# Attention output taken from the spread value rows with zero-padded output weights, instead of from repacked rows

## The diff under test

The numerators are no longer packed through DRAM. The output projection reads `on` itself, with its 16 rows of denominators for each head between the numerators, against weights laid out in the same way with zeros at those rows. It contracts four groups of 128 rows instead of two. `on` gets a second buffer. The reciprocals are spread over all 32 rows of a head and over four groups (four transfers of 32 x 2048 elements instead of eight of 16 x 1024), and GpSimd multiplies 128 x 2048 elements instead of 128 x 1024. The output weights are loaded and quantised in a scratch region, and 16 DMAs started on GpSimd spread them over `wo1` and `wo2`, which are set to zero before.

```diff
--- before.py
+++ after.py
@@ -180,7 +180,7 @@
         for n in ("wq1", "wk1", "wv1", "wq2"):
             squares.append((place("raw_" + n, [P, 2, D], F32, at[0]), place(n, [P, 2, D], F32R)))
         wq1, wk1, wv1, wq2 = (w for _, w in squares)
-        wo1, wo2 = (place(n, [P, 2, D], F32) for n in ("wo1", "wo2"))
+        wo1, wo2 = (place(n, [P, NG, D], F32) for n in ("wo1", "wo2"))
         rowc = place("rowc", [P, 5, D], F32)
         lng = place("lng", [P, 6, 2], F32)
         ff1b = place("ff1b", [P, 2 * FF // P], F32)
@@ -233,7 +233,7 @@
         ut = place("ut", [P, BC, NQ], F32, R1)
         bt = place("bt", [P, NQ], F32)
         R3 = region(13312)
-        rk, rv = (place(n, [P, 2, D], F32, R3 + 2048 * i) for i, n in enumerate(("rk", "rv")))
+        rk, rv, *ro = (place(n, [P, 2, D], F32, R3 + 2048 * i) for i, n in enumerate(("rk", "rv", "ro0", "ro1")))
         qtmp = place("qtmp", [P, 1024], F32, R3 + 8192)
         vst = place("vst", [P, KT, D], F32, R3)
         su_q, su_k, su_v, su_o = ([place(f"su_{n}{z}", [P, 2, 2, w], F32, (R4, R1)[z] + o) for z in range(2)]
@@ -247,8 +247,8 @@
         vg = [place(f"vg{p}", [P, KT, G, 2 * DH1], F32) for p in range(2)]
         vc = place("vc", [P, KT, G * DH1], F32)
         pe1 = place("pe1", [P, 8, NQ], F32)
-        on = place("on", [P, NG, NQ], F32)
-        onp, rB = place("onp", [P, 2, NQ], F32), place("rB", [P, 2, NQ], F32)
+        on = [place(f"on{p}", [P, NG, NQ], F32) for p in range(2)]
+        rB = place("rB", [P, NG, NQ], F32)
         den, rdn = place("den", [P, G * NG * NQ // P], F32), place("rdn", [P, G * NG * NQ // P], F32)
         xres = [place(f"xres{b}", [P, QT, D], F32) for b in range(NB)]
         xn = place("xn", [P, QT, D], F32)
@@ -268,20 +268,19 @@
         values_x = dram("values_x", (NB, P, KT, D), F32)
         residual = dram("residual", (NB, P, QT, D), F32)
         parked, parked2 = dram("parked", (4, P, FF), F32), dram("parked2", (P, 2 * FF), F32)
-        on_d = dram("on_d", (2 * NB, NG, G, DH1, NQ), F32)
         den_d, rden_d = dram("den_d", (2 * NB, G, NG * NQ), F32), dram("rden_d", (2 * NB, G, NG * NQ), F32)
 
         ps = ctx.enter_context(nc.psum_tensor("ps", [P, 8, 512], F32))
 
         names = """settled su_evac su_mm consts_loaded w_loaded a_stored0 a_stored1 su_loaded0 su_loaded1
-            ident_ready pool_step range_part range_done quant_done pads_ready rows_ready
+            ident_ready pool_step range_part range_done quant_done wo_loaded pads_ready rows_ready
             raw_loaded cn_loaded cn_ready xt_loaded x_loaded a_loaded0 a_loaded1 ctx_hi ctx_lo ctx_mask keys_ready
             w_full w_free m_ready qk_done exp_done pv_done u_done b_added p_split sum_mm rec_done b_moved ut_done o0_done
             dve_head consts_stored w_parked v_mm v_evac kp_done k_hi k_r k_mid k_lo kx_stored ky_stored vx_stored xr_ready xr_stored
             b_open xr_back0 xr_back1 xr_back2 xr_back3 w_back ones_ready dve_step pool_b
             side_full x_hi x_lo norm_ready bias_added hi_done mid_done lo_done
             w1_full c_free m1_ready m1_full m1_rows qk1_done exp1_done pv1_done pv_free vg_ready vc_loaded
-            on_stored onp_loaded den_stored den_loaded rec1_done rden_stored rb_loaded on_ready gelu_done out_stored""".split()
+            den_stored den_loaded rec1_done rden_stored rb_loaded on_ready gelu_done out_stored""".split()
         s = {n: sem(n) for n in names}
         side_free = [sem(f"side_free{i}") for i in range(8)]
         ks_loaded = [sem(f"ks_loaded{i}") for i in range(KSLOTS)]
@@ -294,7 +293,7 @@
             return w[:].rearrange("p k n -> p (k n)")
 
 
-        weights = [*(flat(raw) for raw, _ in squares), flat(wo1), flat(wo2),
+        weights = [*(flat(raw) for raw, _ in squares), flat(ro[0]), flat(ro[1]),
                    rk[:, 0, :], rk[0:DB, 1, :], rv[:, 0, :], rv[0:DB, 1, :], *(raw[:] for raw, _ in ff1), flat(w2)]
         STEP = (0, 1, 2, 3, 4, 5, 6, 6, 8, 8, 15, 15, 15, 15, 14)
         STEP_FF1 = 15
@@ -367,7 +366,7 @@
 
             def load_l1_weights():
 
-                for dst, src in (*zip((raw for raw, _ in squares), ("q1", "k1", "v1", "q2")), (wo1, "o1"), (wo2, "o2"),
+                for dst, src in (*zip((raw for raw, _ in squares), ("q1", "k1", "v1", "q2")), (ro[0], "o1"), (ro[1], "o2"),
                                  (w2, "ff2")):
                     sp.dma_start(dst[:], t[src].rearrange("(k p) n -> p k n", p=P)).then_inc(s["w_loaded"], 16)
                 for i, (raw, _) in enumerate(ff1):
@@ -544,35 +543,20 @@
             def denominators(a):
 
                 sp.wait_ge(s["pv_free"], NG * (a + 1))
-                sp.dma_start(den_d[a], on[DH1::2 * DH1, :, :].rearrange("h g n -> h (g n)")) \
+                sp.dma_start(den_d[a], on[a % 2][DH1::2 * DH1, :, :].rearrange("h g n -> h (g n)")) \
                   .then_inc(s["den_stored"], 16)
-                for i in range(G):
-                    sp.dma_start(on_d[a][:, i].rearrange("g r n -> r g n"), on[span(2 * DH1 * i, DH1), :, :]) \
-                      .then_inc(s["on_stored"], 16)
                 sp.wait_ge(s["den_stored"], 16 * (a + 1))
                 sp.dma_start(den[:], den_d[a].rearrange("h (p n) -> (h p) n", n=G * NG * NQ // P)) \
                   .then_inc(s["den_loaded"], 16)
 
-            def pack(a):
-
-                if a:
-                    b, st = (a - 1) % NB, "bc"[(a - 1) // NB]
-                    sp.wait_ge(s["side_full"], SIDE_INDEX[b, f"{st}.o1"] + 1)
-                sp.wait_ge(s["on_stored"], 16 * G * (a + 1))
-                sp.dma_start(onp[:], on_d[a].rearrange("(k e) h r n -> (e h r) k n", e=2)).then_inc(s["onp_loaded"], 16)
-
             def reciprocals(a):
-                if a:
-                    sp.wait_ge(s["on_ready"], a)
                 sp.wait_ge(s["rec1_done"], a + 1)
                 sp.dma_start(rden_d[a].rearrange("h (p n) -> (h p) n", n=G * NG * NQ // P), rdn[:]) \
                   .then_inc(s["rden_stored"], 16)
                 sp.wait_ge(s["rden_stored"], 16 * (a + 1))
-                for e in range(2):
-                    for h in range(G):
-                        src = rden_d[a][h:h + 1, :].rearrange("o (k e n) -> o e k n", e=2, n=NQ)[:, e]
-                        sp.dma_start(rB[span(DH1 * (G * e + h), DH1), :, :], src.to_broadcast((DH1, 2, NQ))) \
-                          .then_inc(s["rb_loaded"], 16)
+                for h in range(G):
+                    sp.dma_start(rB[span(2 * DH1 * h, 2 * DH1), :, :].rearrange("p g n -> p (g n)"),
+                                 rden_d[a][h:h + 1, :].to_broadcast((2 * DH1, NG * NQ))).then_inc(s["rb_loaded"], 16)
 
             def store_output(b):
 
@@ -599,13 +583,11 @@
                         if DEN_AT[a] == now:
                             denominators(a)
                         if REC_AT[a] == now:
-                            pack(a)
                             reciprocals(a)
                     for b in range(NB):
                         if PLACE[b, "c.y1"] + 2 == now:
                             store_output(b)
             denominators(2 * NB - 1)
-            pack(2 * NB - 1)
             reciprocals(2 * NB - 1)
             for b in range(NB):
                 if PLACE[b, "c.y1"] + 2 > first_place(NU - 1) + KT - 1:
@@ -667,6 +649,8 @@
             split_mask(rawB0)
             split_keys(0, cn0)
             pool.wait_ge(s["keys_ready"], 3)
+            pool.memset(wo1[:], 0.0)
+            then(pool.memset(wo2[:], 0.0))
 
             pool.wait_ge(s["w_loaded"], 16 * 15)
             pool.wait_ge(s["consts_loaded"], 16 * 7)
@@ -698,6 +682,13 @@
                     then(pool.tensor_tensor(part, part, q, ALU.add))
                     if i == 14:
                         then(pool.tensor_scalar(part, part, scale(STEP_FF1), None, ALU.mult))
+                if i == 5:
+
+                    for raw, dst in zip(ro, (wo1, wo2)):
+                        for h in range(G):
+                            for odd in range(2):
+                                pool.dma_start(dst[span(32 * h, DH1), odd::2, :],
+                                               raw[span(64 * odd + DH1 * h, DH1), :, :]).then_inc(s["wo_loaded"], 16)
 
             for raw, a, b2 in ((rk, wkA, wkB2), (rv, wvA, wvB2)):
                 then(pool.tensor_copy(a[:], raw[:, 0, :]))
@@ -707,6 +698,7 @@
                 then(pool.tensor_tensor(fold[:, i:i + 1], scale(cq), scale(ck), ALU.mult))
             then(pool.tensor_scalar(fold[:], fold[:], DH1 ** -0.5, None, ALU.mult))
             then(pool.tensor_scalar(ff1b[:, 0:FC], ff1b[:, 0:FC], qd[:, 1, STEP_FF1:STEP_FF1 + 1], None, ALU.mult))
+            pool.wait_ge(s["wo_loaded"], 16 * 16)
             pool.drain().then_inc(s["quant_done"], 1)
             pool.wait_ge(s["w_parked"], 80)
             then(pool.memset(cnS[:, KT - 1, :], 0.0))
@@ -749,9 +741,8 @@
                     .then_inc(s["bias_added"], 1)
 
             def normalise(a):
```

(20 more changed lines are left out.)

## The program it belongs to

```python
# layer 0: 8 heads of 256, queries x (4 x 512 x 256), keys ctx_768 (4 x 1601 x 192)
x = layernorm(softmax(x Wq (ctx Wk)^T / sqrt(256)) (ctx Wv) Wo + x) * gamma + beta
# layer 1: 16 heads of 16; every weight goes through an 8-bit fake quantisation first
x = cross_attn(layernorm(x, ln1), layernorm(x, ln1), q1, k1, v1, o1, o1_b) + x     # 512 keys
x = cross_attn(layernorm(x, ln2), context, q2, k2, v2, o2, o2_b) + x               # 1601 keys
x = geglu_ff(layernorm(x, ln3), ff1, ff1_b, ff2, ff2_b) + x

def cross_attn(x, ctx, qw, kw, vw, ow, ob):
    q = linear(x, qw).reshape(Bq, Nq, H, DH)
    k = linear(ctx, kw).reshape(Bq, Nk, H, DH)
    v = linear(ctx, vw).reshape(Bq, Nk, H, DH)
    sim = jnp.einsum('bihd,bjhd->bhij', q, k) * DH ** (-0.5)
    attn = jax.nn.softmax(sim, axis=-1)
    out = jnp.einsum('bhij,bjhd->bihd', attn, v).reshape(Bq, Nq, D)
    return linear(out, ow, ob)
```

## The kernel as it stood

| | |
|---|---|
| device time, median of 3 | 2925.21 us (2924.18 to 2929.56) |
| the profiled execution: its time, its span | 2925.21 us, 2923.5 us |
| PE busy | 2604.7 us (89%) |
| PE weight loads busy | 1586.8 us (54%) |
| DVE busy | 2103.1 us (72%) |
| ACT busy | 1294.9 us (44%) |
| POOL busy | 288.2 us (10%) |
| DMA queue 1, share of 16 engines | 19.5% |
| chain that ended last | PE 72%, DVE 16%, DMA 3%, SPq 3%, issue 3%, ACT 3% |

### Its profile

How to read it: one execution, slowest core, us unless ns; L and a number is a source line. 1 busy time by engine, 2 the same in 40 slices (tenths; PEclk the granted TensorE clock), 3 DMA queues, 4 the chain that set the end, 5 groups by cost and what they waited for, 6 DMA issues and landing times.

```text
span 2923.5 us, 36027 instructions
## 1 busy us (share of the span) xinstructions
PE 2604.7 (89%) x11964; PEld 1586.8 (54%) x11964; DVE 2103.1 (72%) x3834; ACT 1294.9 (44%) x2304; POOL 288.2 (10%) x166
## 2 busy tenths in 40 slices
PE   4699998999989999899998377878899999999888
PEld 3577876787768777777776122222322324324326
DVE  3798877888777887678884777657787766766733
ACT  0133333333333333333333155654667665665671
POOL 2694002000020000200000100000000000000000
PEclk7799999999999999999999588987999999999999
DMA  8000303001030010200002423322413122212101
GB/s 260 11 8 10 139 12 116 8 4 41 11 113 7 7 41 11 94 26 7 4 1 101 153 79 102 102 75 83 108 54 87 33 64 63 52 45 63 48 1 38
DMA packets 133513, 166.59 MB, mean 57 GB/s; under 512 B 40921, under 2 KB 102109, under 8 KB 133089
## 3 DMA queue, kind: packets, MB, share of 16 engines
q1 hardware_dynamic: 133376, 164.84, 19.5%
HBM read 104.51 MB, written 64.75 MB: 58 GB/s over the span
## 4 chain that ended last, share of the span: by engine, by line
PE 72%; DVE 16%; DMA 3%; SPq 3%; issue 3%; ACT 3%; DVEq 0%; POOL 0%; ACTq 0%; POOLq 0%
PE ps L1116 7%; PE ps L1090 7%; PE ps L1132 6%; DVE nmp L1688 4%; PE ps L893 3%; PE ps L847 3%; PE ps L878 3%; PE ps L882 3%; PE ps L894 3%; PE ps L880 3%; PE ps L895 3%; PE ps L879 3%; PE ps L881 3%; PE ps L897 3%; PE ps L896 3%; DVE nm L1688 3%
## 5 line engine op out<-in xcount | busy, mean ns | idle before, releaser
L1324 ACT ACTIVATE pe<-ps 128x512 f32<-128x512 f32 x1088 | 585.8, 600 | 334.7 <-PE ps L1132 332.1
L1688 DVE TENSOR_REDUCE nmp<-ps 128x1 f32<-128x401 f32 x1024 | 511.1, 567 | 215.4 <-PE ps L1090 214.6
L1192 ACT ACTIVATE pt<-ps 128x512 f32<-128x512 f32 x416 | 248.8, 598 | 876.2 <-PE ps L882 819.3
L1090 PE MATMUL ps<-ks,qs 96*128 96x401 bf16 (+1 forms) x1280 | 434.9, 371 | 111.2 <-DMA ks<-stack_k 38.5
L1132 PE MATMUL ps<-qs,ks 104*128 104x512 bf16 x1088 | 418.0, 397 | 40.8 <-ACT pe L1324 38.7
L1483 DVE TENSOR_TENSOR acc<-acc,pt 128x512 f32<-128x512 f32 x384 | 272.9, 711 | 209.1 <-ACT ph L1193 201.7
L1090 PEld LDWEIGHTS ps<-ks,qs 96*128 96x128 bf16 x1280 | 126.9, 100 | 400.7 <-DVE nmp L1688 203.0
L1485 DVE TENSOR_TENSOR pl<-pt,ph 128x512 fp32r<-128x512 f32 x416 | 290.3, 698 | 0.0
L1425 DVE TENSOR_REDUCE nmp<-ps 128x1 f32<-128x402 f32 x512 | 271.4, 567 | 26.3 <-PE ps L823 25.8
L1132 PEld LDWEIGHTS ps<-qs,ks 104*128 104x128 bf16 x1088 | 105.3, 100 | 271.6 <-ACT pe L1324 173.1
L1193 ACT ACTIVATE ph<-ps 128x512 fp32r<-128x512 f32 x416 | 246.3, 592 | 0.0
(11 more groups left out here) (221 smaller groups left out, 3969.4 us busy)
## 6 DMA issues: line engine op xcount, KB each, us to landing
ks<-stack_kx SPq DMA_DIRECT2D x64, 364.0 KB, 5.2
stack_kx<-stk SPq DMA_DIRECT2D x48, 416.0 KB
abuf<-scr_a SPq DMA_DIRECT2D x32, 256.0 KB, 2.6
ks<-stack_k SPq DMA_DIRECT2D x64, 112.0 KB, 3.5
vc<-values_x SPq DMA_DIRECT2D x16, 416.0 KB, 5.9
stack_q<-stg SPq DMA_DIRECT2D x48, 128.0 KB
stack_k<-stg SPq DMA_DIRECT2D x48, 128.0 KB
qs<-stack_q SPq DMA_DIRECT2D x16, 384.0 KB, 4.3
```

The source lines that it names most:

```text
L1090: pe.matmul(bank(CHUNK_BANKS[slot % CHUNK_DEPTH], kn), qs[0:MROW, u % QSLOTS, i, span(P * q, P)], ks[0:MROW, key_slot(u, i), span(k0, kn)] ...
L1324: sc.activation(pe1[:, n % 8, :], ps[:, SCORE_BANKS[n % SCORE_DEPTH], :], ACT.Exp) \
L1688: dve.tensor_reduce(dst, ps[:, o, 0:m], AX.X, ALU.max, negate=True).then_inc(s["c_free"], 1)
```

## Forecast, written ahead of the run

The prediction took TensorE to set the pace where the change acts: 17 (cross stage and tail) + 11 (self stage) + 3 (GpSimd stalls) - 6 (SyncE's queue) = 25 us slower, so 2950 us, range 2934 to 2962.

## On the chip

Slower: a run takes 0.92% more time than it did.

| | before | after |
|---|---|---|
| device time, median of 4 each | 2926.74 us | 2953.39 us (2949.30 to 2962.76) |
| ratio, with its 95% interval | | 1.0092 (1.0075 to 1.0109), slower |
| span of the profiled execution | 2923.5 us | 2953.7 us |
| PE busy | 2604.7 us | 2633.2 us |
| DVE busy | 2103.1 us | 2106.9 us |

A forecast was written before the change was run, and what follows sets the result against it.

The forecast's parts named there:

- the main term: Output projections on TensorE: matmuls double from 128 to 256, zero rows paid in full; 17 plus 11 us slower.
- the ten halves of the cross stage and the tail: Half projections there: eight more matmuls each, the step having grown by 1.8 us; about 17 us added.
- the six of the self stage: Half projections partly at lower clock: about 2.2 us each, 13 us, some 2 perhaps hidden in waits for VectorE.
- The stalls for GpSimd: GpSimd's multiplication doubles from 2.36 to about 4.7 us, ending just when needed; 3 us over the last four uses.
- The relief of SyncE's queue: Self stage: fewer transfers let next unit's keys and queries load earlier; 2 us for each of three attentions, 6 us saved.
- The rival that this relief hides all of the added matmuls: Self stage: SyncE's queue holds it, earlier loads hide the added matmuls; about 2915 us; chance of over 0.2% faster 0.06.
- the tail gains: Wide stores and repacking: said to run beside the units and give back little else; no term in the sum.
- the setup costs: Spreading the output weights at the start: said to lie behind layer 0; no term in the sum.

## Afterwards

### Why the prediction was right

The prediction was 2950 us, 25 more than before, and 2953.4 was measured, 27 more. The sign, the main term and the size were right. Two smaller terms, which it put at nothing, were missed, with opposite signs.

**The main cause: twice the matmuls, on the engine that sets the pace.** The prediction said that the contraction over four groups instead of two is paid in full, whatever the rows hold, because TensorE runs the projections in its program order between the steps of the attention. With two groups of matmuls on a tile of zeros added to the kernel before, and nothing else changed, it took 2952.5 us against 2925.8 (ratio 1.009): the whole slowdown. With everything else of the change kept but only two of the four groups multiplied, it took 2924.3 against 2925.8 (ratio 1.000). An instruction on weights and one on zeros took 379 ns alike, and eight more in a step lengthened it by 1.73 us. The Trainium skill says so of short contractions, in "TensorE: Matmul & The Clock Gate", section "Why this matters for your kernels": a single matmul with a contraction of 32 takes as long as one of 128. The traces agree: in layer 0 a matmul that contracts 67 rows takes 396 ns on average, and one that contracts 128 rows takes 392. From the page of the kernel before:

```profile
L882 PE MATMUL ps<-qbm,cBm 67*128 67x512 f32 x416 | 164.7, 396 | 0.0
L881 PE MATMUL ps<-qb,cB 128*128 128x512 f32 x416 | 163.0, 392 | 0.0
```

**The size of that term.** The output projections run in 16 halves. Predicted were 17 us for the ten halves of the cross stage and the tail, and 11 for the six of the self stage (13, less 2 hidden in waits). Measured, with the matmuls alone added, were 19.2 and 8.6. The step in the cross stage grew from 4.81 to 6.54 us, 1.73 for eight instructions, where 1.8 had been taken from the step before. In the self stage a half grew by 1.8 us on average (the six took 16.3 us together before and 26.8 with the matmuls added), where 2.2 had been guessed for a lower clock. Of these 10.5 us, 8.6 lengthened the stage.

**The stalls for GpSimd.** The prediction allowed 3 us for waits on GpSimd's multiplication, doubled to 4.7 us and just in time. It took 4.52, and ahead of the half projection that the prediction looked at it was done 1.75 us before its reader began. It had started 6.3 us before that reader, where the shorter one had started 4.7 us before it: the four transfers of reciprocals are issued in 1.7 us where eight took 3.6. TensorE waited for it once, in the tail, for 1.3 us.

**The relief of SyncE's queue.** The prediction took 6 us off in the self stage, because SyncE issues fewer transfers and the next unit's keys and queries stand in the same queue. TensorE's waits for queries before, with the matmuls alone added, with everything but the added matmuls, and after the full change (us in total, times, longest):

```profile
PE ps L1090 <- DMA qs<-stack_q: 17.2, 8, 3.6
PE ps L1092 <- DMA qs<-stack_q: 12.6, 7, 4.4
PE ps L1081 <- DMA qs<-stack_q: 13.8, 6, 3.9
PE ps L1081 <- DMA qs<-stack_q: 11.6, 5, 4.0
```

With everything but the added matmuls the waits fell by 3.4 us and the self stage took 3.8 us less. The mechanism is likely there, but smaller, and no run has the shorter queue alone. The added matmuls alone also shorten these waits, by 4.6 us, as TensorE comes later to them. So the two effects seem to compete for the same waits: with the matmuls added the full change's self stage is only 0.5 us shorter than that of the matmuls alone, which single executions cannot tell from nothing. The 6 us were too much. The rival that this relief hides all of the added matmuls and makes the kernel faster, at about 2915 us, is refuted by the measured time: the waits for queries were 17.2 us in all, and in the cross stage, where 15.9 us arose, TensorE waits for no transfer.

**Missed: the tail gains.** The prediction said that the stores and the repacking ran beside the units and gave back little else. In the tail they gave back more. The load of the denominators stood behind the four stores of numerators, and the reciprocals began 3.3 us after its issue; without the stores it took 1.6. VectorE waits for it ahead of feed-forward work that frees TensorE's banks, so TensorE waited 3.97 us before and 1.07 after. And the granted clock was lower behind the wait. The two windows below begin with the same work, the 12 feed-forward matmuls behind that wait, in the kernel before and then after (us, busy time of PE, PEld, DVE, ACT, POOL with instructions, granted clock, DMA share, GB/s):

```profile
2858.00:2866.00 8.00, 5.85 (x14) 4.21 (x15) 4.66 (x7) 0.00 (x0) 0.00 (x0) 0.57 0.44 127
```

```profile
2888.00:2894.00 6.00, 4.50 (x19) 3.52 (x20) 4.01 (x6) 0.00 (x0) 0.00 (x0) 1.00 0.67 150
```

Before, the granted clock behind that wait is 0.57 of full, so mostly the lower level of 1.2 GHz, and a matmul of this work took 0.63 us; after, it is 1.00, that is 2.4 GHz, and it took 0.39. From the start of the last matmul ahead of the wait to the start of the twelfth behind it, the three kernels with the stores (before, matmuls alone, spreading alone) took 9.2 us each, and the three without them 4.1 to 4.2. That is 5 us gained, less 1.3 us of the new wait for GpSimd. So the tail became 2.1 us shorter although its projections take 3.5 us more. About 1.6 us of this is chance: soon after a later wait of 3.74 us in the tail the clock fell for a while before and not after, and VectorE's wait for these matmuls was 9.70 us before and 8.11 after.

**Missed: the setup costs.** The prediction said that the spreading of the output weights over their padded layout lies behind layer 0, and gave it no cost. Added alone to the kernel before, it cost about 6 us (2931.7 against 2925.8, ratio 1.0021, interval 1.0009 to 1.0033). After the change its last transfer is issued at 152.1 us, and GpSimd comes to the wait for it at 266.7 us, so nothing waits for it; it costs by what it does to its neighbours. All six traces agree on where: between the same two VectorE operations, at 216.9 and 271.4 us in the kernel before, 54.5 us pass before and 54.5 with the matmuls alone, but 59.9 after the change, 60.5 with everything but the added matmuls, 60.0 with the spreading alone and 59.7 with its transfers moved. After the change, GpSimd and VectorE in layer 0:

```profile
233.31 2.69 POOL L681 TENSOR_TENSOR qtmp<-qtmp,w 128x1024 f32<-128x1024 f32 x1
...
233.87 2.68 DVE L1475 TENSOR_TENSOR acc<-acc,pt 128x512 f32<-128x512 f32 x1
...
236.08 2.67 POOL L682 TENSOR_TENSOR w<-w,qtmp 128x1024 f32<-128x1024 f32 x1
...
236.47 2.82 DVE L1477 TENSOR_TENSOR pl<-pt,ph 128x512 fp32r<-128x512 f32 x1
...
239.42 2.07 PE L895 MATMUL ps<-acc,onesf 128*128 128x512 f32 x2 [4.18 <-DVE pl L1477]
```

Elementwise operations of 0.69 us on VectorE last as long as the GpSimd operations beside them, and where they close a head TensorE idles 4.18 us. That these operations hold each other up agrees with the Trainium skill, "SBUF — State Buffer", section "SBUF: two separate sides": VectorE, in an operation with two inputs in SBUF, and GpSimd, in one that reads SBUF, need the same pair of ports, which the first locks for its whole instruction while the other one blocks. The kernel before has such a stretched pair too, in the middle of a head, where TensorE has no idle of over 1 us. What stays open is why the spreading makes it worse. The pattern fits a shift of GpSimd's work, by some 12 us after the change, against VectorE's. But with the 16 transfers moved behind the quantisation, GpSimd was 7.9 us late by its 14th weight tile without any transfer in front, and layer 0 was still 5.2 us longer. That kernel still zeroes the two padded tiles ahead of the quantisation; no run has the zeroing without the transfers, so it is not shown which of the two starts the shift. It took 2947.2 us in all, some 6 us less than the changed kernel, and its trace does not show where from.

So the sum is about 27 for the matmuls and 6 for the setup, less 5 to 8 for all that got cheaper. This last figure is a subtraction: 5 from the whole (27 us), 8 from the kernel with everything but the added matmuls (no difference), and each is uncertain by several us. The forecast of 25 was close partly by luck: the two missed terms cancel, and so do the errors in the two small terms, stalls of 3 us that measured 1.3 and a relief of 6 us that measured at most 3.8.

### What to carry to other kernels

On an engine that sets the pace, price a layout that saves a repacking by the instructions that it adds there, and count padded rows as full ones: 128 more matmul instructions cost 27 us here, and the round trip that they replaced had cost some 5 to 8, by subtraction. A transfer that runs beside the work still has a price where something else stands behind it in its queue; look at the tail, where nothing covers it. And a piece of setup that nobody waits for can still cost time: here about 6 us, probably by pushing GpSimd's work against VectorE's.

### What the runs showed of the hardware

- VectorE's operations on two tiles in SBUF took 2.67 to 2.82 us beside GpSimd's `TENSOR_TENSOR` of 2.67 to 2.69 us, against 0.69 us alone. Which one is hit moves with the timing, and GpSimd's own operations stretch too (a quantisation step of 3.72 us took 4.54 to 4.68 in places, before and after the change).
- The load of the denominators landed 3.3 us after its issue with four stores issued just before it on the queue, and 1.7 us after it without them (medians of eight).
- A wait of 3.9 to 4.0 us of TensorE in the tail was followed by matmuls of 0.63 us in all three traces that have it; with a wait of 1.1 to 1.2 us they took 0.39 to 0.40 us, in the other three. The length of the wait alone does not decide: behind a later wait of 3.74 us, the same in all six, the second matmul took 0.39 to 0.40 us in five traces and 0.63 in one (everything but the added matmuls), and in the changed kernel the granted clock stayed at 1.00 there.
- An fp32 matmul instruction with 256 moving columns shows 379 ns, but 16 in a row took 3.72 us, one every 0.22 us. Weights or zeros made no difference.
